# A Mamba layer with a mixture of experts: two SyncE transfers at later pairs, and silu, pads and bias handled otherwise behind the scans

### What is the reference?

```python
def mamba(x, ...):                      # x: (4, 2048, 256)
    x_in, z = split(x @ in_proj_w.T + in_proj_b)          # 512 channels each
    x_conv = silu(causal_conv4(x_in) + conv_b)
    dt_low, B, C = split(x_conv @ x_proj_w.T)             # 64, 16, 16
    dt = softplus(dt_low @ dt_proj_w.T + dt_proj_b)
    # for each token: A_bar = exp(dt * A)
    # h = A_bar * h + (A_bar - 1) / A * B * x ;  y = sum_s(h * C) + D * x
    return (y * silu(z)) @ out_proj_w.T + out_proj_b

def ffn(x, ...):
    p = sigmoid(x @ gate_w + gate_b)
    values, chosen = top_k(p, 2);  values /= sum(values)
    expert_e(x) = (silu(x @ wg[e]) * (x @ wu[e])) @ wd[e]
    return x + shared(x) + sum over chosen of value * expert(x)

x = layernorm(x + mamba(x))
x = layernorm(ffn(x))
```

### What was edited?

In the scans, SyncE reloads `x_tok` at pair 9 instead of 8, and stores `x1_t` at pair 22 instead of 16. Behind them: the pad rows of an expert are held whole in SBUF and written in one transfer of 259 columns instead of two (256 and 3), half of them issued by SyncE and half by ScalarE; VectorE zeroes the array. The output bias of the last unit is broadcast by a DMA and added to the rows by VectorE, in place of four matmuls; the gate's bias goes in with one matmul instead of four. In the last stage, ScalarE's silu of unit i + 2 stands ahead of the root of unit i instead of behind the normalisation of unit i - 1.

```diff
--- before.py
+++ after.py
@@ -358,6 +358,7 @@
                 56, 57, 58]
         DU_AT = [None, None, 3, None, 5, None, None, 12, None, 14, None, None, None, 23, None, 29, None, None, 33, None, 37,
                  None, None, 43, None, 47, None, None, None, 57, None, 59]
+        TOKENS_AT, ROWS_OUT_AT = 9, 22
         SCATTER_AT = (1, 2, 3, 5, 9, 10, 12, 14)
         ADD_RELU_AT = (59, 60, 18, 20)
         Z_AT = (49, 5)
@@ -542,11 +543,11 @@
                     nu, ni = after(u, i, B_LEAD)
                     if plain(ni) and not (plan is last and nu != u):
                         load_b(nu, ni)
-                    if i == SCATTER_AT[-1] // 2 + 1 and plan is not second:
+                    if i == TOKENS_AT and plan is not second:
 
                         sp.wait_ge(scattered, count(u, 16 * 2 * TT, 0))
                         sp.dma_start(x_tok[:], d["x_tok"][number(later(u, -1))]).then_inc(x_tok_in, 16)
-                    if i == 16 and plan is not second:
+                    if i == ROWS_OUT_AT and plan is not second:
                         emptied_all(sp, plan, u, [max("t0", "t1", key=ORDER.get)])
                         sp.dma_start(d["x1_t"][number(later(u, -1))], x1_t).then_inc(x1_t_out, 16)
                     if plan is not last:
@@ -1437,8 +1438,8 @@
         last_rows = sb("x_last", [P, 2, TT, ROW])
         x_tok = last_rows[:, 0, :, 0:DM]
         stats, mean_var, spread = kept.stats, kept.mean_var, kept.spread
-        zeros = sb("zeros", [P, DM])
-        pad_columns = sb("pad_columns", [P, 2 * NE, ROW - DM])
+        spare_columns = sb("spare_columns", [P, NE, ROW - DM])
+        b_out_rep = sb("b_out_rep", [P, DM])
         steps = sb("steps", [P, TILES])
         tile_seq = sb("tile_seq", [P, SLOT_TILES])
         region_of = sb("region_of", [P, 1])
@@ -1471,11 +1472,13 @@
 
 
         NG = 4
-        gathered = sb("gathered", [P, NG, 2, TT, DM])
-        room = gathered[:].rearrange("p n r t f -> p (n r t f)")
+        gathered_room = sb("gathered", [P, 2 * BODY * DM + max(NE * ROW, NG * 2 * TT * DM - 2 * BODY * DM)])
+        gathered = gathered_room[:, 0:NG * 2 * TT * DM].rearrange("p (n r t f) -> p n r t f", n=NG, r=2, t=TT)
+        room = gathered_room[:]
         y_slots = room[:, 0:BODY * DM].rearrange("p (c f) -> p c f", c=BODY)
         xt = room[:, BODY * DM:(BODY + 4) * DM].rearrange("p (a f) -> p a f", a=4)
         small = room[:, (BODY + 4) * DM:(BODY + 8) * DM].rearrange("p (a f) -> p a f", a=8)
+        pad_rows = room[:, 2 * BODY * DM:2 * BODY * DM + NE * ROW].rearrange("p (e f) -> p e f", e=NE)
         x_slots = room[:, (BODY + 8) * DM:(BODY + 8) * DM + BODY * ROW].rearrange("p (c f) -> p c f", c=BODY)
         e_silu, e_hidden, e_hidden_t = small[:, 0:2], small[:, 2:4], small[:, 4:6]
 
@@ -1503,6 +1506,7 @@
         x_last_in = sem("x_last_in")
         made = sem("moe_constants_made")
         out_made = sem("out_made")
+        biased = sem("biased")
         norm_step = sem("last_norm_step")
         std_ready = sem("last_std_ready")
         turned = sem("turned")
@@ -1517,6 +1521,7 @@
         columns = sem("last_columns")
         copied = sem("x_last_copied")
         spare_zeroed = sem("spare_zeroed")
+        pads_zeroed = sem("pads_zeroed")
         padded = sem("padded")
         following_turned = sem("following_turned")
         ends_made = sem("ends_made")
@@ -1550,7 +1555,7 @@
         out_stored = [sem(f"out_stored{q}") for q in range(4)]
 
         MOE_NORM = 2 * TT + 3
-        MADE = 8
+        MADE = 9
         LAST_NORM = 3 + 2 * TT + 2 + TT
 
         BODIES = SLOT_TILES // BODY
@@ -1571,11 +1576,23 @@
         def tile_no(r, c):
             return r * BODY + c
 
+        def write_pads(eng, some):
+
+            eng.wait_ge(pads_zeroed, 1)
+            eng.wait_ge(made, MADE)
+            eng.wait_ge(step, PADS_AT)
+            pad_regs = [eng.alloc_register(f"pad{e}") for e in range(NE)]
+            eng.load(pad_regs, pad[0:1, 0:NE])
+            for e in some:
+                at = eng.snap(pad_regs[e], min_val=0, max_val=SPARE - P)
+                eng.dma_start(d["x_rows"][bass.ds(at, P)], pad_rows[:, e]).then_inc(padded, 16)
+
         block = ctx.enter_context(nc.Block())
 
         @block.sync
         def _(sp):
             sp.dma_start(x_tok[:], d["x_tok"][LAST]).then_inc(x_last_in, 16)
+            sp.dma_start(b_out_rep[:], d["b_out"].to_broadcast([P, DM])).then_inc(x_last_in, 16)
             sp.dma_start(w_up[:, 0:6], d["w_up"][:, 0:6]).then_inc(experts_in, 16)
             sp.dma_start(w_down[:], d["w_down"]).then_inc(experts_in, 16)
             sp.dma_start(w_up[:, 6:], d["w_up"][:, 6:]).then_inc(experts_in, 16)
@@ -1583,22 +1600,16 @@
 
             sp.wait_ge(made, MADE)
             spare = d["x_rows"][SPARE:].rearrange("(s p) f -> p s f", p=P)
-            sp.dma_start(spare[:, :, DM:], pad_columns[:, NE:]).then_inc(spare_zeroed, 16)
-            sp.dma_start(spare[:, :, 0:DM],
-                         zeros[:].unsqueeze(1).to_broadcast([P, NE, DM])).then_inc(spare_zeroed, 16)
-
-
-            sp.wait_ge(step, PADS_AT)
-            pad_regs = [sp.alloc_register(f"pad{e}") for e in range(NE)]
-            sp.load(pad_regs, pad[0:1, 0:NE])
-            for e, reg in enumerate(pad_regs):
-                at = sp.snap(reg, min_val=0, max_val=SPARE - P)
-                sp.dma_start(d["x_rows"][bass.ds(at, P), 0:DM], zeros[:]).then_inc(padded, 16)
-                sp.dma_start(d["x_rows"][bass.ds(at, P), DM:], pad_columns[:, e]).then_inc(padded, 16)
+            sp.wait_ge(pads_zeroed, 1)
+            sp.dma_start(spare[:, :, DM:], spare_columns[:]).then_inc(spare_zeroed, 16)
+            sp.dma_start(spare[:, :, 0:DM], pad_rows[:, :, 0:DM]).then_inc(spare_zeroed, 16)
+
+
+            write_pads(sp, range(0, NE, 2))
 
             sp.wait_ge(scattered_before, 16 * 2 * TT)
             sp.wait_ge(scattered, 16 * 2 * TT)
-            sp.wait_ge(padded, 2 * 16 * NE)
+            sp.wait_ge(padded, 16 * NE)
             sp.wait_ge(spare_zeroed, 2 * 16)
             sp.wait_ge(step, OWNERS_AT)
             row_regs = [sp.alloc_register(f"row{c}") for c in range(2 * BODY)]
@@ -1658,10 +1669,10 @@
             nc.gpsimd.tensor_tensor(kept.rows[:, :, SUM], kept.top[:, :, 0], kept.top[:, :, 1], ALU.add).then_inc(columns, 1)
             pool.wait_ge(columns, 3)
             scatter(kept.rows, 0, scattered_before)
-            nc.gpsimd.memset(zeros[:], 0.0).then_inc(made, 1)
-            nc.gpsimd.iota(pad_columns[:, :, 0], pattern=[[P, 2 * NE]], base=PAST, channel_multiplier=1,
-                           allow_small_or_imprecise_dtypes=True).then_inc(made, 1)
-            nc.gpsimd.memset(pad_columns[:, :, 1:], 1.0).then_inc(made, 1)
+            for first, pads in ((0, pad_rows[:, :, DM:]), (NE, spare_columns[:])):
+                nc.gpsimd.iota(pads[:, :, 0], pattern=[[P, NE]], base=PAST + first * P, channel_multiplier=1,
+                               allow_small_or_imprecise_dtypes=True).then_inc(made, 1)
+                nc.gpsimd.memset(pads[:, :, 1:], 1.0).then_inc(made, 1)
             nc.gpsimd.memset(lane_one[:], 1.0).then_inc(made, 1)
             nc.gpsimd.iota(steps[:], pattern=[[P, TILES]], base=0, channel_multiplier=0,
                            allow_small_or_imprecise_dtypes=True).then_inc(made, 1)
@@ -1719,6 +1730,7 @@
             nc.scalar.activation(score, score, ACT.Copy, scale=-1.0, bias=-1.0).then_inc(exp_ready, 1)
             act.wait_ge(norm_step, LAST_NORM)
             nc.scalar.activation(last_rows[:, 1, :, 0:DM], x_tok, ACT.Copy).then_inc(copied, 1)
+            write_pads(act, range(1, NE, 2))
 
 
             def hidden_t(r, c, k):
@@ -1759,19 +1771,18 @@
             gate(0)
             gate(1)
             for i in range(UNITS):
+                if i + 2 < UNITS:
+                    gate(i + 2)
                 root(i)
                 if i > 0:
                     normalise(i - 1)
-                if i + 2 < UNITS:
-                    gate(i + 2)
             normalise(LAST)
 
         @block.tensor
         def _(pe):
             for tt in range(TT):
-                nc.tensor.matmul(o_ps[:, tt], kept.ones[:], kept.b_out[:], start=True, stop=False)
                 for c in range(CH):
-                    one = nc.tensor.matmul(o_ps[:, tt], y_gated[:, c, tt * P:(tt + 1) * P], kept.w_out[:, c], start=False, stop=(c == CH - 1))
+                    one = nc.tensor.matmul(o_ps[:, tt], y_gated[:, c, tt * P:(tt + 1) * P], kept.w_out[:, c], start=(c == 0), stop=(c == CH - 1))
                 if tt % 2 == 1:
                     one.then_inc(out_made, 1)
             pe.wait_ge(norm_step, LAST_NORM)
@@ -1780,11 +1791,13 @@
                     one = nc.tensor.transpose(turn_ps[:, k, tt * P:(tt + 1) * P], x_tok[:, tt, k * P:(k + 1) * P], ident[:])
                 one.then_inc(turned, 1)
             pe.wait_ge(x1_t_last, 2)
```

(11 more changed lines are left out.)

### What does the profiler show before the change?

The page is one execution under the profiler, slowest core; times in us unless marked ns, Lnnn a source line. Parts: engine busy times, 40 slices in busy tenths (PEclk is TensorE's granted clock), DMA queues, the critical chain, the costliest instruction groups (busy, mean ns, idle before and its releaser), DMA issues. The chain is left out here.

```text
span 3001.5 us, 37905 instructions
## 1 busy us (share of the span) xinstructions
PE 2609.9 (87%) x9672; PEld 1468.9 (49%) x9673; DVE 2408.4 (80%) x3893; ACT 1805.7 (60%) x3533; POOL 2317.0 (77%) x2093
## 2 busy tenths in 40 slices
PE   6989898989898998989898888988989878499985
PEld 2445454545444444444444444444545444377743
DVE  3989797979898889888888889797979797366644
ACT  5575756676766666666757575758575743132356
POOL 2889887979797979797979797879889787355542
PEclk8999999999999999999999999999989989699998
DMA  3333433333333333333433343334242333766564
GB/s 88 95 107 92 123 96 114 106 100 113 93 121 97 117 94 120 93 116 95 118 97 108 103 108 103 101 100 117 90 123 92 107 106 104 197 184 185 172 196 161
DMA packets 250465, 349.20 MB, mean 116 GB/s; under 512 B 77863, under 2 KB 125483, under 8 KB 249772
## 3 DMA queue, kind: packets, MB, share of 16 engines
q1 hardware_dynamic: 234684, 302.34, 34.5%
q0 software_dynamic: 15600, 44.79, 4.3%
HBM read 288.59 MB, written 58.45 MB: 116 GB/s over the span
## 5 line engine op out<-in xcount | busy, mean ns | idle before, releaser
L671 POOL TENSOR_TENSOR hc<-h,c_rep 128x512 f32<-128x512 f32 x832 | 1084.4, 1310 | 279.5 <-DMA c_rep<-bc_rows 128.2
L1025 PE MATMUL y_ps<-hc,dg_inv 128*128 128x512 f32 x1664 | 894.7, 630 | 102.7 <-POOL hc L671 101.7
L654 POOL TENSOR_TENSOR h<-x_conv,b_rep 128x512 f32<-128x512 f32 x640 | 809.9, 1270 | 60.0 <-ACT carry L778 39.5
L1213 DVE TENSOR_TENSOR_SCAN h<-a_ps,carry,h 128x512 f32<-128x512 f32 x640 | 809.2, 1273 | 38.9 <-ACT score L822 33.6
L764 ACT ACTIVATE a_ps<-dt,a_mat 128x512 f32<-128x512 f32 x640 | 438.1, 686 | 592.7 <-DVE h L1213 592.0
L1041 PEld LDWEIGHTS g_ps<-b_steps,x_conv_rows 128*128 128x128 f32 x3072 | 405.1, 195 | 282.4 <-issue 276.0
L1025 PEld LDWEIGHTS y_ps<-hc,dg_inv 128*128 128x128 f32 x1664 | 300.8, 197 | 448.4 <-issue 224.5
L1197 DVE SCALAR_TENSOR_TENSOR h<-a_ps,h 128x512 f32<-128x512 f32 x640 | 429.2, 671 | 109.2 <-ACT a_ps L764 89.7
L1041 PE MATMUL g_ps<-b_steps,x_conv_rows 128*128 128x128 f32 x3072 | 418.1, 280 | 63.3 <-DVE carry L1229 32.6
L764 ACT ACTIVATE h<-dt,a_mat 128x512 f32<-128x512 f32 x384 | 266.6, 710 | 3.5 <-POOL hc L671 3.1
L1095 PE MATMUL work<-x_in,dg_tap 128*128 128x512 f32 x512 | 258.9, 595 | 2.9 <-ACT x_in L835 2.2
(11 more groups left out here) (249 smaller groups left out, 3660.3 us busy)
## 6 DMA issues: line engine op xcount, KB each, us to landing
c_rep<-bc_rows SPq DMA_DIRECT2D x512, 256.0 KB, 3.4
b_rep<-bc_rows SPq DMA_DIRECT2D x320, 256.0 KB, 3.7
gathered<-slot_rows SPq DMA_DIRECT2D x144, 129.5 KB, 2.1
gathered<-y_planes SPq DMA_DIRECT2D x32, 512.0 KB, 5.6
x_t<-in_x_t SPq DMA_DIRECT2D x16, 512.0 KB, 5.0
x_tok<-in_x_tok SPq DMA_DIRECT2D x16, 512.0 KB, 5.3
out<-mixed_rows SPq DMA_DIRECT2D x16, 512.0 KB, 3.1
x_t_rows<-y_gated SPq DMA_DIRECT2D x15, 512.0 KB, 2.9
```

The source lines that it names most:

```text
L654: nc.gpsimd.tensor_tensor(h[:, i % SLOTS, e], x_conv[:, u[1] % 2, chunk(i, e)], b_rep[:, n % BS], ALU.mult).then_inc(u_ready, 1)
L671: nc.gpsimd.tensor_tensor(hc[:, i % HCS, e], h[:, i % SLOTS, e], c_rep[:, i % CS], ALU.mult).then_inc(hc_pool, 1)
L1025: nc.tensor.matmul(y_ps[:, e], by, hc[:, i % HCS, e], start=first_one, stop=(i % HALF == HALF - 1)).then_inc(summed, 1)
L1213: nc.vector.tensor_tensor_scan(slot, a_ps[:, e], slot, before_it, ALU.mult, ALU.add).then_inc(scanned, 1)
```

### How long did it take before?

| what | value |
|---|---|
| time, median of 3 | 3000.46 us (2999.53 to 3004.32) |
| the profiled execution's own time | 3003.41 us |
| its span in the profile | 3001.5 us |
| mean granted TensorE clock | 0.942 of full speed |
| busy: PE, DVE, ACT, POOL | 2609.9, 2408.4, 1805.7, 2317.0 us |
| DMA | 349.20 MB, mean 116 GB/s |

### What was predicted before the run?

The prediction saw three engines near their limit in the scans, the pad chain behind them, and a circle through silu last; 65 + 14 + 30 = 109 us off 3000.5 gave 2891 us, 8 times in 10 between 2850 and 2938.

### What happened to the run time?

The edit saved 3.7% of the run time.

| | before | changed |
|---|---|---|
| time, median of 4 | 2999.99 us (2997.56 to 3004.32) | 2890.11 us (2887.39 to 2894.04) |
| ratio, 95% interval | | 0.9633 (0.9616 to 0.9651) |
| span in the profile | 3001.5 us | 2890.5 us |
| mean granted TensorE clock | 0.942 | 0.961 |

The kernel is 3.7% faster. The two profiles, cut at the same four events, show where the 111.0 us of the spans come from. The events are the start of VectorE's last `y_gated` product, the landing of the first expert rows, the start of the first load of planes, and the end.

The account below looks back on a forecast made before the run.

Parts of the forecast that it names:

- 65 us for the store: Scans: moving the row store to pair 22 removes GpSimd's 8.5 us wait per unit; half credited, 15 x 4.3 us.
- 14 us for the stage behind the scans: Between scans and experts: 11 us saved on the pad transfers plus about 3 us for the dropped bias matmuls.
- 30 us for the last stage: Last stage: silu ahead of the root saves 2.0 us in each of 15 units.
- a store whose wait held back the loads behind it in SyncE's queue: Scans: SyncE's in-order store at pair 16 waits 20.4 us a unit; c_rep loads behind it make GpSimd wait 8.5.
- The way to a loss that the prediction named: Scans and last stage: store waits again at pair 22, units start about 1 us later, transfers hold last stage: 3015 us; slower 0.03.
- half of 8.5 us: Scans: GpSimd had worked ahead and catches up afterwards, so only 4.3 us a unit counted as gain, an estimate.
- The token reload: Scans: the later reload has no wait of its own to remove and brings nothing.
- The pads: Between scans and experts: 24 us on the chain; issues take a quarter of the time, bytes and scatter remain, 11 us saved.
- the path that the prediction had: Between scans and experts: SyncE's 32 pad transfers, from 2573.3 to the last landing at 2597.3, put 24 us on the chain.
- The biases: Between scans and experts: dropping bias matmuls gives about 3 us more.
- Silu ahead of the root: Last stage: silu runs while VectorE mixes, so ScalarE's own 5.3 us sets the pace of a unit, not 8.2 us.
- The bound that the prediction named: Last stage: at most 2.9 us less per unit, with ScalarE's own work setting the pace.

### Why was the prediction right, and where one of its terms failed?

The prediction was 2891 us, by a sum of 65 us for the store, 14 us for the stage behind the scans and 30 us for the last stage; measured were 2890.11 us. That the total is within 1 us is luck: by the stages of the profiles the terms are 73, 5 and 36 us, and the experts' tiles took 2 us more, so the errors cancel.

**The main cause: a store whose wait held back the loads behind it in SyncE's queue.** This step was right. SyncE waited 20.4 us in each of 15 units for the transposed tokens of a store, and could not issue the loads of C rows meanwhile; GpSimd, which multiplies the scanned states by these rows, ran out of them and stood 8.5 us. With that store alone moved from pair 16 to 22 the kernel took 2931.3 us against 2997.7, both waits were gone, and the end of the scans came 73 us sooner, all that it does in the changed kernel. The way to a loss that the prediction named, a store that waits again at pair 22, did not come about. VectorE had waited for the same rows too, 1.8 us in a unit, and no longer does.

**How much of the wait was a loss.** The prediction took half of 8.5 us, because GpSimd would catch up. Measured: 73.05 / 15 = 4.9 us in a unit, 57% of the wait. With the store at pair 18 GpSimd still stood 2.7 us in a unit for its rows, and the kernel was as fast (2928.5 us). Late rows partly take the place of waits that GpSimd has anyway: its waits for VectorE, TensorE and the rows add up to 161.7 us at pair 22, 158.3 us at pair 18 and 231.6 us at pair 16. So the 2.7 us cost nothing, and of the 8.5 us 3.9 us took the place of other waits and 4.7 us came on top. From what size on a late load costs something, between 2.7 and 8.5 us, no run shows. By the profiles the term was 8 us too small; by the times of the kernel with this store alone, 66 us (61 to 71 by the interval), it was right.

**The token reload was given nothing.** With it left at pair 8 the scans end at the same time, within 0.1 us. The four profiled kernels with both transfers moved end them between 2466.7 and 2469.1 us, so a gain of up to 2 us could hide there.

**The pads: the step that failed.** The prediction took the 24 us between the first pad issue and the last landing for a cost of the issues, quartered those, and credited 11 us (with 3 more for the biases). The issues fell from 17.1 us only to 6.4 us, as one of a whole row takes longer (10.7 us for 16 on one queue) than one of a part (17.1 us for 32), and the load of the registers ahead of them took 3.7 us instead of 1.2. Above all, the stretch from the pads' offsets to the last landing hardly followed: 23.3 us after 25.2. The DMA engines were busy through it: their share is 1.00 over 24.0 us of it before and 0.98 over 23.15 us in the changed kernel. What sets its end in these two profiles is the whole burst, the zeroing of the spare rows that stands ahead of the pads in the queue, the pads, and the scatter. The two bursts, before and changed (stretch, length, busy engines, clock, DMA share, GB/s):

```profile
2563.50:2597.30 33.80, 6.07 (x31) 4.42 (x31) 5.85 (x38) 2.71 (x4) 8.69 (x16) 0.50 1.02 172
```

```profile
2492.00:2519.50 27.50, 2.89 (x18) 1.49 (x18) 4.56 (x25) 1.28 (x1) 8.56 (x14) 0.50 0.98 218
```

The burst is 6.3 us shorter, at 218 GB/s instead of 172. In the five profiled kernels with pads in two pieces it took 30.8 to 36.3 us, in the two with whole rows and all the zeros 27.5 and 27.8 us; whether it is the whole rows or the zeros' other source, no run separates. But it now starts 1.5 us later after the scans, because GpSimd sets the last of the constants only when its first scatter has landed, and waits 9.83 us for that instead of 8.24. 6.3 - 1.5 = 4.8 us are what is left, and the stage is 4.7 us shorter. Two runs bear out that the issues count for little here. With all pads issued by SyncE alone, in 10.7 us instead of 6.4 on two queues, the stage took the same 54.9 us. With the 2 MB of zeros ahead of them left out, the stretch fell from 23.3 to 17.4 us, and the kernel took 2883.3 us. This agrees with the Trainium skill, "DMA: Bandwidth & Descriptors", section "Issuing engines are not separate DMA queues": transfers of all queues run on the same engines, and another issuing engine saves only the time of issuing.

**The burst does not set the end in every execution.** With only the store at pair 22, or only silu, moved, the profiles show TensorE at a granted clock of 0.51 and 0.58 in the first 7 us of this stage (1.00 before). VectorE had the pads' offsets 34.1 and 36.5 us after the scans' last product, and the last of the 32 pad transfers landed 1.8 and 2.1 us after its issue began, where it took 6.85 us before and 3.3 and 4.4 us in the two other kernels with such pads; over the last 6 to 7 us of the issues the DMA share was 0.52 and 0.46. There the chain goes through the matmuls and the issues, which is the path that the prediction had. The stage took 59.3 and 61.9 us in them, 56.4 to 59.5 us in the three other kernels with pads and biases as before, and 54.9 us in the two with both changed and all the zeros: 1.5 to 7 us less, never 14.

**The biases.** Four matmuls less, then three, and one VectorE addition more: VectorE had the pads' offsets 27.05 us after the scans' last product instead of 29.93 (2542.15 to 2572.08 before, 2469.10 to 2496.15 after), 2.9 us as predicted. But in these two profiles the end of the burst is set by its bytes and by GpSimd's start of it, so this gain was not on the path. The pads and biases together were worth about 4 us when the kernel with them (2890.1 us) is set beside the one without (2894.2 us), though the intervals of the two ratios overlap.

**Silu ahead of the root.** Right in its mechanism. Before, VectorE stood 4.1 us in each unit for silu and ScalarE 2.8 us for VectorE's norm sums, each waiting on the other in turn: 64.9 and 45.0 us over the stage. After it they are 7.3 and 7.8 us, and the period is 5.5 us against ScalarE's 5.3 us of work. Of these 5.3 us 2.6 are two table loads of 1.28 us, as silu and the root follow each other in every unit; they are the next thing to look at, and no run here touches them. The bound that the prediction named, 2.9 us a unit, was nearly reached (35.6 / 15 = 2.4 us), where it took 2.0 for fear of the transfers. These do run closer, 260 GB/s against 188, and held up little: VectorE waited once for GpSimd's sum of planes, 2.7 us. ScalarE's 7.8 us for the norm sums are about as much as is missing to the bound (43.5 - 35.6 us). That they are what is missing is argued and not tested; the operation that ScalarE waits for took up to 2.2 us instead of 0.17, as told below under the hardware. With this edit alone the time was 2967.8 us against 2997.7.

**What stays open.** The experts' tiles took 264.9 us before and 267.2 us in the changed kernel, but 266.1 us where only the store was moved and 266.9 us where only pads and biases were left as before. So most of the 2.3 us belongs to no part of the pads or biases; what it is wasn't settled.

### What carries over to other kernels?

Look at what an in-order queue waits for, not only at what the engines wait for: a transfer that waits long holds back the loads behind it. A part of the wait is covered by the lead of the loads already issued (11.5 to 11.9 us here), and a part of the rest by waits that the using engine has anyway. Once nothing is left beyond these, moving the transfer further brings nothing (pair 18 did as well as 22).

Before counting issues as the price of a burst, look at the DMA share of that stretch: where it is near 1, fewer or parallel issues save little, and what shortened it here was fewer bytes (5.9 us for 2 MB). Where the last transfer lands 2 us after its issue and the share is about a half, the issues count again. Profile more than one execution of such a stage: in five kernels with the same code for it, it took 56.4 to 61.9 us. In a circle between two engines, put first the operation whose input is ready while the other engine works.

### What did the runs show of the hardware?

A small VectorE operation was held for as long as GpSimd worked. In the last stage of the changed kernel VectorE's addition of EPS, 128x4 float32, took up to 2.2 us instead of 0.17, and it ended when GpSimd's 2.35 us sum of planes did. VectorE, then GpSimd (start us, us, instruction):

```profile
2834.36 0.36 DVE L2083 BATCH_NORM_AGGREGATE moe_mean_var<-moe_stats 128x2 f32<-128x6 f32 x4
2834.76 1.63 DVE L2086 TENSOR_SCALAR moe_spread<-moe_mean_var 128x4 f32<-128x4 f32 x1
...
2840.18 0.17 DVE L2086 TENSOR_SCALAR moe_spread<-moe_mean_var 128x4 f32<-128x4 f32 x1
```

```profile
2834.01 2.35 POOL L1718 TENSOR_TENSOR gathered<-gathered 128x1024 f32<-128x1024 f32 x1 [3.08 <-DMA gathered<-y_planes]
2840.78 2.35 POOL L1718 TENSOR_TENSOR gathered<-gathered 128x1024 f32<-128x1024 f32 x1 [4.41 <-DMA gathered<-y_planes]
```

GpSimd ended at 2836.36 and the held operation at 2836.39; the next one, with GpSimd idle, took 0.17 us. The aggregation at 2834.36 ran beside the same GpSimd instruction in its usual time (0.36 us for four), so only some VectorE operations are held. Before the change all 16 took 0.17 us: the order of the stage then kept the two apart. In all five profiled kernels with silu ahead of the root the median was 1.4 to 1.6 us, in the three others 0.17. The Trainium skill, "SBUF — State Buffer", section "SBUF: two separate sides", says that VectorE and GpSimd share a pair of ports under an exclusive lock, which an operation of VectorE in one of its two-port modes cannot get while a GpSimd instruction holds it. The end times above agree. In this stage it cost at most the 7.8 us that ScalarE waited for these operations; for the rest ScalarE's work sets the period.

The load of 16 register values from SBUF took 1.17 to 1.21 us in the kernel before and in the one without the spare zeros, but 3.6 to 3.7 us, on SyncE and ScalarE alike, in both kernels that issued the spare zeros just ahead from 16 separate blocks per partition (SyncE's issue of that transfer took 2.4 to 2.9 us, against 1.4 to 1.6 from one repeated block). With this transfer left out it was short, so it is the transfer that lengthens it; by what way, no run shows.
